# Order of three short pieces of work at stage borders: the last projection of mixer A by halves, the first expert tile's transpose, and the last expert tile's cross product

### Which function is being tuned?

```python
# mixer A, its end
y = y * silu(z)              # 2048 x 256
out = y @ out_proj_w.T       # 256 -> 128, two contraction halves of 128
return out + residual

# mixture of experts, twice (stages f and g)
out = swiglu(x, shared_gate_up, shared_down)     # shared expert, inner width 938
top_p, sel = top_k(softmax(x @ gate_weight.T), 2)
for e in range(8):
    y = swiglu(x, experts_gate_up[e], experts_down[e])
    out = out + cw[..., e:e + 1] * y
```

### What was edited?

In mixer A, PE waits for each half of the gated y before that half's matmul, instead of for both before the first. In the expert stages the transpose of the first tile (`turn_row(0)`, `turned(0)`) moves to a place ahead of the last early step (q = 23) on PE, ACT and DVE. The last tile's `crossed` moves on ACT from a place ahead of `silu(25)` to one behind `high(24)`, and its `finish` on DVE from ahead of `product(25)` to behind `low(24)`.

```diff
             def project(g, bank):
-                pe.wait_ge(yz_ready, (g + 1) * FT)
                 for f in range(FT):
+                    pe.wait_ge(yz_ready, g * FT + f + 1)
                     last = nc.tensor.matmul(ps[:, bank, :], w_out[:, f, :], yz[:, f, :], start=(f == 0), stop=(f == FT - 1))
...
             for q in range(NPRE):
+                if q == NPRE - 1:
+                    turn_row(0)
                 gate_up(q)
...
-                if q == NPRE - 1:
-                    turn_row(0)
...
                 if q == NPRE - 1:
                     high(q - 1)
+                    act.wait_ge(rows_stored, 16 * TOP * NCH)
+                    act.wait_ge(share_ready, 1)
+                    turned(0)
                 silu(q)
...
-            act.wait_ge(rows_stored, 16 * TOP * NCH)
-            act.wait_ge(share_ready, 1)
-            turned(0)
             high(NPRE - 1)
...
             silu(NPRE)
-            crossed(SLOT_TILES - 1)
             for q in range(NPRE + 1, NQ):
                 silu(q)
                 high(q - 1)
+                if q == NPRE + 1:
+                    crossed(SLOT_TILES - 1)
...
                 if q == NPRE - 1:
                     low(q - 1)
+                    turned(0)
                 product(q)
...
-            turned(0)
             low(NPRE - 1)
...
             product(NPRE)
-            finish(SLOT_TILES - 1)
             for q in range(NPRE + 1, NQ):
                 product(q)
                 low(q - 1)
+                if q == NPRE + 1:
+                    finish(SLOT_TILES - 1)
```

### What does the profiler show before the change?

One profiled execution on the slowest core, in us unless ns is written; L12 is line 12 of the kernel. 1 busy time (PEld: TensorE's weight loads), 2 busy tenths in 40 slices (PEclk: granted clock), 3 DMA queues, 4 the chain that ended last, 5 costly groups with the idle time before them and its releaser, 6 DMA issues. The chain is left out here.

```text
span 990.7 us, 16133 instructions
## 1 busy us (share of the span) xinstructions
PE 948.8 (96%) x4705; PEld 675.0 (68%) x4705; DVE 725.1 (73%) x1198; ACT 569.6 (57%) x1049; POOL 616.6 (62%) x482
## 2 busy tenths in 40 slices
PE   7988999989999999999999999999999999999997
PEld 2323333333567799999998556666667999999996
DVE  5999999999588665666665797775596666666656
ACT  7764655654542555555554788787723555555553
POOL 1789897999431977955531388853306777567432
PEclk9999999997999999999999999999999999999999
DMA  5223323363331133322000400000702322320104
GB/s 175 68 67 77 84 78 75 88 117 88 117 118 61 27 93 94 78 75 79 30 31 25 128 1 1 2 1 1 227 1 77 86 87 64 101 76 24 33 24 134
DMA packets 69247, 69.70 MB, mean 70 GB/s; under 512 B 14952, under 2 KB 51568, under 8 KB 69168
## 3 DMA queue, kind: packets, MB, share of 16 engines
q1 hardware_dynamic: 64176, 58.44, 20.6%
q0 software_dynamic: 4992, 10.23, 3.9%
HBM read 58.00 MB, written 10.62 MB: 69 GB/s over the span
## 5 line engine op out<-in xcount | busy, mean ns | idle before, releaser
L878 POOL TENSOR_TENSOR a_hc<-a_h,a_c_sb 128x512 f32<-128x512 f32 x128 | 159.9, 1271 | 41.6 <-DVE a_h L774 41.6
L488 PE MATMUL ps<-a_hc,eye 128*128 128x512 f32 x256 | 135.1, 644 | 9.8 <-POOL a_hc L878 9.2
L638 ACT ACTIVATE ps<-a_delta,a_neg_a 128x512 f32<-128x512 f32 x128 | 87.1, 689 | 70.0 <-DVE a_h L774 68.3
L488 PEld LDWEIGHTS ps<-a_hc,eye 128*128 128x128 f32 x256 | 46.0, 197 | 78.1 <-POOL a_hc L878 40.1
L774 DVE TENSOR_TENSOR_SCAN a_h<-ps,a_state,a_b_u 128x512 f32<-128x512 f32 x64 | 78.5, 1264 | 1.3 <-ACT ps L638 1.2
L774 DVE TENSOR_TENSOR_SCAN a_h<-ps,a_b_u 128x512 f32<-128x512 f32 x64 | 75.0, 1204 | 3.2 <-ACT ps L638 3.0
L1282 PE MATMUL ps<-g_ring_rounded,g_q_hi_rounded 128*128 x312 | 77.1, 337 | 0.0
L1282 PE MATMUL ps<-f_ring_rounded,f_q_hi_rounded 128*128 x312 | 77.0, 337 | 0.0
L1135 POOL DMA_INDIRECT g_rows<-xn_rows,g_source x39 | 37.2, 954 | 57.0 <-DVE g_source L1768 35.5
L1135 POOL DMA_INDIRECT f_rows<-xn_rows,f_source x39 | 37.3, 956 | 52.4 <-DVE f_source L1768 35.5
L1146 POOL DMA_INDIRECT token_rows<-f_rows,f_back x39 | 37.9, 973 | 49.4 <-DVE f_rows L1820 26.4
(11 more groups left out here) (495 smaller groups left out, 2748.7 us busy)
## 6 DMA issues: line engine op xcount, KB each, us to landing
a_c_sb<-c_rows SPq DMA_DIRECT2D x64, 256.0 KB, 3.4
f_ring<-in_gu SPq DMA_DIRECT2D x16, 469.0 KB, 4.4
g_ring<-in_gu SPq DMA_DIRECT2D x16, 469.0 KB, 4.5
f_ring<-in_dn SPq DMA_DIRECT2D x8, 512.0 KB, 5.8
g_ring<-in_dn SPq DMA_DIRECT2D x8, 512.0 KB, 7.0
xn_rows<-f_work SPq DMA_DIRECT2D x8, 256.0 KB, 4.1
f_rows<-token_rows SPq DMA_DIRECT2D x8, 256.0 KB, 4.9
xn_rows<-g_work SPq DMA_DIRECT2D x8, 256.0 KB, 4.7
```

The source lines that it names most:

```text
L488: nc.tensor.matmul(ps[:, Y + f, :], k.eye[:, :], hc[:, s % WAITING, :], start=False, stop=(n == NST - 1)).then_inc(y_added, 1)
L638: nc.scalar.activation(ps[:, A + m % NA, :], delta[:, f, cols(g)], ACT.Exp, scale=neg_a[:, f, n:n + 1])\
L878: nc.gpsimd.tensor_tensor(hc[:, m % WAITING, :], h[:, s % DEPTH, :], c_sb[:, i % RING, :], ALU.mult)\
```

### How long did it take before?

| what | value |
| --- | --- |
| time of the runs, median (range) | 996.98 us (995.71 to 997.1) |
| the profiled execution's own time | 992.97 us |
| its span | 990.7 us |
| PE busy | 948.8 us, 96% of the span |
| DVE busy | 725.1 us, 73% |
| POOL busy | 616.6 us, 62% |
| ACT busy | 569.6 us, 57% |
| PE idle until POOL's `a_hc` (L878), all of it | 9.2 us |
| mean granted clock of TensorE | 0.988 of full |

### What happened to the run time?

The edit hardly moved the run time (-0.28%).

The changed kernel took 994.13 us, the median of 17 runs (990.42 to 996.26); the kernel before, timed beside it, took 996.98 us (992.32 to 998.68, 17 runs). The ratio is 0.9972, with a 95% interval of 0.996 to 0.9984: 2.8 us less, between 1.6 and 4.0 us.

A forecast was written before the change was run, and what follows sets the result against it. PE was taken to bound the kernel, with each part aimed at a short idle stretch of it. The terms -0.9 - 0.4 - 0.9 + 0.9 summed to -1.3 us, 995.7 us, between 993.7 and 997.5 us.

The forecast's parts named there:

- the projection: End of mixer A: two of the four passes move into PE's 0.87 us idle time before the second half, -0.9 us.
- the first tile: First expert tile in f and g: PE waits for the split; moving it ahead gives -0.2 us each, -0.4 us.
- f's loads come back as evenly as PE needs them: Tail of f: in this case f gains 0.9 us too and the time is 993.9 us.
- The last tile in g: Behind g's last expert tile: product(25) is done early and low(24) ends sooner by about PE's idle 0.88 us, -0.9 us.
- The last tile in f: Behind f's last expert tile: later finish delays POOL's add, which takes the gain and costs its own delay, +0.9 us.
- The way to the other side: Later finish holds PE in f and g, +0.9 us each; first tile's split delays step 23; with disturbed loads, 999.2 us.

### Why was the prediction right about the projection and stage g, and wrong about stage f and the first tile?

**The main cause of the gain** is PE starting sooner at three hand-overs: the last projection of mixer A, and the work of the shared expert behind the last expert tile in f and in g. Between fixed points of the traces the projection gave 0.92 us, the last tile's late cross product 0.8 us in g, and 0.8 us in f (1.19 us against the one execution profiled before). That is 2.5 to 2.9 us, and 2.8 us (1.6 to 4.0) were measured. The forecast was 1.3 us less. It missed in two terms that lie on opposite sides: the tail of f was forecast 0.9 us longer and came out 0.8 us shorter, and the first tile was forecast to give 0.4 us and gave nothing. The forecast had also named 993.9 us, for the case that f's loads come back as evenly as PE needs them. The measured 994.1 us is close to that, partly by luck, as the first tile's 0.4 us was in it too. Of the three outcomes with chances, faster by over 0.2% came (0.28%), which had 0.34, and not the one within 0.2%, which had 0.58.

Here finish(37) is DVE's finish of the last expert tile but one, which the change leaves alone, and the centring is PE's first work for mixer B; between them lies the tail of f.

**The projection, forecast -0.9 us: right.** PE had waited 0.87 us for the second half of its input with the first half lying ready. With that edit alone in the kernel, the time from the second half's gating to the add was 1.90 us, as in the whole change, in place of 2.83 us.

**The last tile in g, forecast -0.9 us: right, and 0.8 us in size.** DVE had stood in finish for 2.67 us, with product(25) and low(24) behind it. With the finish behind low(24), PE's down product of step 24 has less than 0.1 us of idle time before it, where it had 0.88 us. From finish(37) to PE's last transposes of the returned rows g took 20.09 us in place of 20.87 us. POOL's adds did not hold PE there: behind its second transposes PE waited 0.57 us before and 0.56 us after for DVE's low part of step 30.

**The last tile in f, forecast +0.9 us, came to -0.8 us: this step failed.** It said that the later finish delays the loads back and POOL's adds by as much, and that PE, which had already waited 1.00 us for such an add, would end later by the whole delay. Two things were wrong in it, and the second decides.

First, the wait was not all binding. With the projection's edit alone, and finish where it had always been, PE did not wait for that add; the low part of step 30 held it 0.55 us instead, and the tail of f, finish(37) to the centring, took 20.86 us. It took 20.86 us too with the first tile's edit alone, where PE did wait 0.58 us for the add. So a wait of about 0.6 us costs nothing there. In the execution profiled before, with 1.00 us, it was 21.27 us.

Second, the way back, from finish to POOL's second add, was taken as unchanged, and it was shorter with the late finish, in every trace:

| finish of the last tile | kernel | start of finish to start of POOL's second add in f | finish(37) to centring in f |
| --- | --- | --- | --- |
| early | before | 12.68 us | 21.27 us |
| early | projection alone | 11.45 us | 20.86 us |
| early | first tile alone | 12.24 us | 20.86 us |
| late | whole change | 10.41 us | 20.08 us |
| late | last tile alone | 10.41 us | 20.06 us |
| two steps later still | whole change but for that | 9.82 us | 23.07 us |

Finish came 0.90 us later against finish(37), and the way back was 1.04 to 2.27 us shorter, so POOL's second add came no later. What f then gained is what g gained: PE's down product of step 30, which waits for DVE's low part, started 18.57 us behind finish(37) in the changed kernel and 19.37 us behind it with the projection's edit alone. With the ways back of the three early traces the mechanism of the failed step would have held: an estimate from the same rows, 6.28 us to the finish, the way back, and 3.22 us from there to the centring, gives tails of 21.0 to 22.2 us, 0.1 to 0.9 us longer than those traces had. So f's gain hangs on the shorter way back, of which there is one profiled execution for each kernel. The timing of the whole change, 1.6 to 4.0 us less, rules out the forecast's f (0.9 and 0.8 us gained and 0.9 us lost make 0.8 us less), but not an f that gains nothing (1.7 us less).

With the last tile's cross product and finish 3.8 us later still, the tail of f grew by 3.0 us. Of the 0.8 us between the two, 0.6 us was the way back, shorter again, and some 0.2 us was room in the tail.

**The first tile, forecast -0.4 us for both stages, came to nothing: this step failed too.** It took the split of the transposed tile, and the product of step 23 close behind it, for what releases PE, since the profile names the split before an idle time of 0.77 us. PE was at work on its own: reading two table entries and forming the address took its sequencer 1.7 us in one chain, which ended at 326.9 us, while the split ended at 326.22 us. With the split moved 1.6 us ahead of PE's start, and nothing else changed, PE started exactly as before, 4.34 us behind the start of the last matmul of step 22. In all six traces PE started 1.80 or 1.81 us in f, and 1.56 to 1.60 us in g, behind the end of DVE's low part of step 22, wherever the split stood.

**The way to the other side**, that the later finish would hold PE in both stages and the time be 999.2 us, needs a finish later than this change makes it: pushed two steps of the shared expert further it does, and the kernel takes 1003.46 us, of which the trace shows 6.1 us in the two tails.

**Open:** why the loads back in f are faster with the late finish, told below, and whether the clock's fall at the start of f has to do with the projection's edit. It was seen in two of the three executions profiled with that edit and in none of the three without it. The timing of that edit alone, 0.7 us less with an interval from 2.1 us less to 0.7 us more, neither shows such a cost nor rules it out.

### What carries over to other kernels?

Where an engine waits for two pieces of input and the first lies ready, give each piece its own wait; and where a small late operation blocks an in-order engine, put it behind the work that the busiest engine needs next, as long as its own chain has room, and look whether that chain takes as long as before. Measure that room by pushing the operation further back in a kernel of its own, as one trace's wait for that chain is neither fixed nor all binding.

Before hurrying the releaser that a profile names, look whether the waiting engine's own sequencer was free: register loads and address work ahead of an instruction stand in rows of their own. To compare two kernels whose runs spread by more than the effect, take the same fixed points in both traces and compare the stretches between them, not the spans.

### What did the runs show of the hardware that was not expected?

**An instruction packet among the loads back.** The eight loads of the rows in f, 256 KB each, were issued over 7.76 us in the trace of before and over 5.91 us in that of after. The DMA view of the 12 us behind the first of them, for the kernel before (queue: packets, MB, share):

```profile
DMA packets 4624, 2.72 MB, mean 227 GB/s; under 512 B 283, under 2 KB 4406, under 8 KB 4623
q1 hardware_dynamic: 4623, 2.70, 75.8%
q8 instruction: 1, 0.02, 1.1%
```

and for the changed kernel:

```profile
DMA packets 4800, 2.89 MB, mean 241 GB/s; under 512 B 320, under 2 KB 4544, under 8 KB 4800
q1 hardware_dynamic: 4800, 2.89, 83.8%
```

In all three traces with the early finish one packet of the queue q8 lies 3 to 5 us behind the first load in f; in all three with the late one it lies before the first load. In f its place and the length of the loads go together, three against three; that one makes the other is not shown, and no run moved the packet alone. Stage g speaks for caution: no packet of that queue lies among its eight loads in any of the six traces, and they were issued over 5.19 to 6.21 us, so these times differ by 1 us without it. (A packet of the second instruction queue, q14, lies there in five of them, and in none among the loads of f.) The Trainium skill, page "Runtime: NRT & Kernel Launch", section "Instruction fetch mechanics", says that an engine's instructions are refilled in blocks of 16 KiB by a DMA queue of its sequencer. The profile's page of the changed kernel agrees for this queue: its 46 packets carry 0.75 MB, which is 16 KB each. A second instruction queue, q14, moved 33 packets with 0.27 MB, 8 KB each.

**The clock fell to its lower level right at a stage's start** in two of six profiled executions, with 5 and 7 matmuls done in two microseconds where the four others did 12 to 15. From the add to x to f's first expert tile these two took 67.7 us and the four others 64.4 to 65.1 us. PE had been busy 0.94 us of the two microseconds from 262 to 264 us, then without a pause while the clock fell. With the last tile's edit alone it had the same 0.94 us from 264 to 266 us, and the clock stayed at 1.00 in the windows behind, so that pause alone doesn't bring the fall.
